# Loads of the next batch ahead of both stores, and another order of work in the first batch, in an attention kernel over 32 images

## The edit

SyncE's loop issues the two loads of x and the load of `tok` ahead of both stores. In the first batch alone: ScalarE rounds the first half of the next x ahead of the exponentials of half 0, and GpSimd splits it ahead of its e_lo tiles; ScalarE rounds, and VectorE splits, the four g tiles of the next batch ahead of the exponentials and of the subtractions of half 1; in the prologue the key bias products stand between the splits of g, and the last of them behind the bias of the output.

```diff
--- before.py
+++ after.py
@@ -263,10 +263,10 @@
             load_tokens(1)
 
             def batch(b):
-                store(b - 1, 0)
                 load(b + 1)
                 sp.wait_ge(xt_lo, HALVES * (b + 1))
                 load_tokens(b + 1)
+                store(b - 1, 0)
                 store(b - 1, 1)
 
             with sp.Fori(0, B // 2 - 1) as i:
@@ -344,12 +344,12 @@
                 if not first:
                     add_residual(b - 1, 0, 1 - par)
                 if first:
+                    split_x(b + 1, 0)
                     pool.wait_ge(e_lo, 1)
                 for c in range(1 if first else 0, CHUNKS):
                     split_p(h, 0, c)
                 if first:
-                    for th in range(HALVES):
-                        split_x(b + 1, th)
+                    split_x(b + 1, 1)
                 for c in range(1, CHUNKS):
                     sum_chunk(h, 0, c)
                 sum_pair(h)
@@ -477,6 +477,7 @@
                 if not first:
                     keep_residual(b, par)
                 if first:
+                    round_x(b + 1, 0)
                     for c in range(CHUNKS):
                         exp_chunk(h, 0, c)
                         round_p(h, 0, c)
@@ -491,16 +492,19 @@
                     if not first and kt == CB:
                         round_p(h, 0, CHUNKS - 1)
                 if not last:
-                    for th in range(HALVES):
+                    for th in range(1 if first else 0, HALVES):
                         round_x(b + 1, th)
                     for th in range(HALVES):
                         round_tokens(b + 1, 1 - par, th)
                     key_bias(b + 1, 1 - par)
+                if first:
+                    for t in range(GT):
+                        round_g(b + 1, t)
                 for c in range(CHUNKS):
                     exp_chunk(h + 1, 1, c)
-                    if 0 < c < CHUNKS - 1 or (c > 0 and last):
+                    if 0 < c < CHUNKS - 1 or (c > 0 and (first or last)):
                         round_p(h + 1, 1, c - 1)
-                if last:
+                if first or last:
                     round_p(h + 1, 1, CHUNKS - 1)
                 else:
                     for t in range(GT):
@@ -692,16 +696,16 @@
             dve.wait_ge(w_cols_ready, 2)
             for t in range(GT):
                 split_g(0, t)
-                if t == CB - 1:
-                    for kt in range(KT // 2):
+                if t >= CB - 1:
+                    for kt in range(2 * (t - CB + 1), 2 * (t - CB + 2)):
                         key_bias_step(0, kt, tok_first, u_first)
-            for kt in range(KT // 2, KT):
-                key_bias_step(0, kt, tok_first, u_first)
+            key_bias_step(0, KT - 2, tok_first, u_first)
             dve.wait_ge(wb_ready, 1)
             nc.vector.reduce_sum(ws[:], wb[:], AX.X).then_inc(ws_ready, 1)
             dve.wait_ge(ws_ready, 1)
             dve.wait_ge(bout_loaded, 16)
             nc.vector.tensor_tensor(fb[:], ws[:], bout[:], ALU.add).then_inc(fb_ready, 1)
+            key_bias_step(0, KT - 1, tok_first, u_first)
 
             def split_wv():
                 dve.wait_ge(wv_full, 1)
@@ -765,6 +769,9 @@
                 if not first:
                     for ob in range(CB):
                         scale_output(b - 1, 1, ob)
+                if first:
+                    for t in range(GT):
+                        split_g(b + 1, t)
                 for c in range(CHUNKS):
                     subtract_max(h + 1, 1, c)
                 if last:
@@ -790,7 +797,7 @@
                         finish_tail(b, par, ob)
                     add_last(b, par)
                 else:
-                    for t in range(GT):
+                    for t in range(0, 0 if first else GT):
                         split_g(b + 1, t)
                     for cb in range(CB):
                         split_u(h, cb)
```

## The program it belongs to

```python
def reference(x, w_in, b_in, w_out, b_out):
    skip = x
    qkv = jnp.einsum('oc,bchw->bohw', w_in, x) + b_in[None, :, None, None]
    q, k, v = jnp.split(qkv, 3, axis=1)
    scores = jnp.einsum('bchw,bcHW->bhwHW', q, k).reshape(b, h, w, h * w) / math.sqrt(c)
    attn = jax.nn.softmax(scores, axis=-1).reshape(b, h, w, h, w)
    att = jnp.einsum('bhwHW,bcHW->bchw', attn, v)
    out = jnp.einsum('oc,bchw->bohw', w_out, att) + b_out[None, :, None, None]
    return out + skip
```

## The kernel as it stood

| | before |
|---|---|
| median of 3 runs | 1836.08 us (1835.8 to 1836.4) |
| profiled execution: time, span | 1835.78 us, 1834.0 us |
| TensorE busy (matmul) | 1772.8 us, 97% |
| GpSimd busy | 1593.6 us, 87% |
| VectorE busy | 1456.9 us, 79% |
| ScalarE busy | 1172.4 us, 64% |
| DMA, mean share of the 16 engines | 16.7% on the main queue |
| idle of GpSimd ahead of e_lo, longest single wait | 15.3 us, in the first batch |

### Profiler output for the unedited kernel

One profiled execution on the slowest core, in us unless ns is written; L12 is line 12 of the kernel. 1 busy time (PEld: TensorE's weight loads), 2 busy tenths in 40 slices (PEclk: granted clock), 3 DMA queues, 4 the chain that ended last, 5 costly groups with the idle time before them and its releaser, 6 DMA issues.

```text
span 1834.0 us, 27553 instructions
## 1 busy us (share of the span) xinstructions
PE 1772.8 (97%) x7732; PEld 1452.6 (79%) x7732; DVE 1456.9 (79%) x2985; ACT 1172.4 (64%) x1505; POOL 1593.6 (87%) x707
## 2 busy tenths in 40 slices
PE   9899999999999999999999999999999999999999
PEld 8678878788787878778787787877878778788787
DVE  7777877778878788787787877878778878778787
ACT  6667566576665766666657666666576665665664
POOL 3999888898989989889888898888898888988896
PEclk9999999999999999999999999999999999999999
DMA  3102212022120221201212112111022120221200
GB/s 124 42 29 70 69 57 67 14 69 69 57 69 12 69 69 58 69 29 52 69 58 69 40 41 69 61 66 67 14 69 69 58 69 12 69 69 58 69 23 35
DMA packets 69847, 102.90 MB, mean 56 GB/s; under 512 B 3328, under 2 KB 36480, under 8 KB 69760
## 3 DMA queue, kind: packets, MB, share of 16 engines
q1 hardware_dynamic: 68944, 101.85, 16.7%
q10 hardware_dynamic: 816, 0.27, 0.1%
HBM read 68.55 MB, written 33.55 MB: 56 GB/s over the span
## 4 chain that ended last, share of the span: by engine, by line
POOL 70%; issue 22%; PE 4%; DVE 1%; ACT 1%; DMA 1%; POOLq 1%; SPq 0%; DVEq 0%; ACTq 0%
POOL e_lo L302 26%; POOL dsum L314 22%; POOL o L326 8%; POOL xt_lo L296 8%; POOL x_lo L288 7%; PE ring L810 2%; PE pv L925 1%; PE ring L883 1%; DMA tok<-in_x_tok 0%; DMA raw<-in_x 0%; POOL dsum L320 0%; ACT s L435 0%; ACT e_hi L442 0%; DVE s L615 0%; POOLq L72 0%
## 5 line engine op out<-in xcount | busy, mean ns | idle before, releaser
L302 POOL TENSOR_TENSOR e_lo<-s,e_hi 128x1024 fp32r<-128x1024 f32 x254 | 603.5, 2405 | 129.6 <-ACT e_hi L442 129.6
L435 ACT ACTIVATE s<-s 128x1024 f32<-128x1024 f32 x256 | 271.0, 1059 | 382.8 <-DVE s L615 378.6
L428 ACT ACTIVATE s<-ring,sk 128x512 f32<-128x512 f32 x512 | 351.6, 694 | 215.4 <-PE ring L810 214.1
L925 PE MATMUL pv<-e_hi,xt_lo 128*128 128x512 f32 x1008 | 392.2, 389 | 0.0
L925 PE MATMUL pv<-e_hi,xt_hi 128*128 128x512 f32 x1008 | 392.1, 389 | 0.0
L925 PE MATMUL pv<-e_lo,xt_hi 128*128 128x512 f32 x1008 | 392.1, 389 | 0.0
L810 PE MATMUL ring<-x_hi,g_lo 128*128 128x512 f32 x1024 | 322.8, 397 | 48.8 <-DVE g_lo L628 48.8
L314 POOL TENSOR_TENSOR dsum<-dsum,s 128x1024 f32<-128x1024 f32 x126 | 303.0, 2404 | 18.1
L810 PE MATMUL ring<-x_hi,g_hi 128*128 128x512 f32 x1024 | 318.4, 392 | 0.0
L810 PE MATMUL ring<-x_lo,g_hi 128*128 128x512 f32 x1024 | 318.1, 392 | 0.0
L615 DVE TENSOR_TENSOR s<-s,mb 128x1024 f32<-128x1024 f32 x256 | 294.9, 1214 | 0.1
(11 more groups left out here) (110 smaller groups left out, 2478.4 us busy)
## 6 DMA issues: line engine op xcount, KB each, us to landing
raw<-in_x SPq DMA_DIRECT2D x64, 512.0 KB, 5.3
out<-o SPq DMA_DIRECT2D x63, 512.0 KB, 2.8
tok<-in_x_tok SPq DMA_DIRECT2D x31, 1024.0 KB, 7.9
s<-in_x_tok SPq DMA_DIRECT2D x1, 1024.0 KB, 8.8
tok<-in_L_conv_w_in SPq DMA_DIRECT2D x1, 512.0 KB, 3.8
tok<-in_L_conv_w_out SPq DMA_DIRECT2D x1, 256.0 KB, 8.9
tok<-in_L_conv_w_in SPq DMA_DIRECT2D x1, 256.0 KB, 7.2
wout_t<-in_w_out_t SPq DMA_DIRECT2D x1, 256.0 KB, 7.3
```

The costliest lines, as they stand in the source:

```text
L302: nc.gpsimd.tensor_tensor(e["lo"][:, part, :], s[j][:, part, :], e["hi"][:, part, :].bitcast(F32), ALU.subtract).then_inc(e_lo, 1)
L428: nc.scalar.activation(s[j][:, kt, :], ring[score_slot(j, kt)][:], ACT.Identity, bias=sk[par][:, kt:kt + 1]).then_inc(scores_out, 1)
L435: nc.scalar.activation(s[j][:, part, :], s[j][:, part, :], ACT.Exp, scale=SCALE).then_inc(exp_done, 1)
L925: last = nc.tensor.matmul(pv[ob][:], xt[par][a][:, kt, ob * P:(ob + 1) * P], e[m_][:, kt, :], start=(kt == 0 and i == 0), stop=(kt == KT - ...
```

## On the chip

The kernel now needs 3.6% less time.

| | before | after |
|---|---|---|
| median | 1835.94 us (4 runs, 1835.19 to 1836.4) | 1769.35 us (4 runs, 1769.18 to 1770.19) |
| ratio to before | | 0.9639, 95% interval 0.9622 to 0.9655 |
| span of the profiled execution | 1834.0 us | 1767.7 us |
| TensorE busy | 1772.8 us, 97% | 1754.7 us, 99% |
| idle of TensorE put down to g_lo | 48.8 us | none |

The kernel is 66.6 us faster, 3.6%.

A forecast was written before the change was run, and what follows sets the result against it. The prediction took TensorE to set the pace, stalled once a batch at the first scores by late g_lo. From 1836 us it took 48 for the loop and 2 for the first batch: 1786 us, between 1774 and 1803.

The forecast's parts named there:

- The chain from the tokens to TensorE: Loop: VectorE's 3.8 us token wait delays maximum to g tiles; removing it ends TensorE's 1.9 us stall a batch at g_lo.
- The landing time: Loop token load: issued at 647.4 instead of 654.9, with the same 8.1 us, tokens land at 655.5, before VectorE asks at 659.2.
- 47 us over fifteen pairs, I take 48, as some issue gaps stay: Loop gain: TensorE's idle share, 3.16 us in two batches, gives 47 us; g_lo waits gave 56 us; 48 was taken.
- "issue" gaps: TensorE in the loop: some gaps put down to issue were expected to stay, so 48 us was taken as the gain.
- a clock term for the first batch: End of first batch: clock at 0.86 and TensorE idle 6.5 of 25 us, both taken away for some 8 us.
- The two batches that the prediction scaled up: Loop: TensorE's idle share of 3.16 us in two batches, scaled to 47 us over fifteen pairs.
- 2 us net: First batch: some 8 us won by g ahead of the exponentials, most coming back as a new wait, 2 us left.
- the giveback: First batch: GpSimd's token split still ends about 82 to 84 us, some 10 us later against TensorE, delaying the next token load.
- GpSimd as the next limit: GpSimd, busy 100.4 of 112.9 us, becomes the limit; each batch loses 0.2 us, about 1842 us; slower by over 0.2%: 0.03.

The follow-up runs named there:

- tokens late: Changed kernel, with the token load also waiting for GpSimd's first e_lo tile of half 0 of the batch: 1851.43 us, ratio 1.0073.
- tokens behind the store: Changed kernel, with the token load moved behind the store of half 0, x loads still ahead of it: 1775.68 us, ratio 0.9663.

## Looking back

### Why the prediction was right in its cause and too small in its size

The main cause is the token wait in the loop, and SyncE's order alone takes it away: with that order alone the kernel took 1768.75 us (0.9625 of the kernel before), as fast as the whole change with 1769.35 us (0.9639); without it, the first-batch and prologue edits took 1839.76 us (1.0013).

**The chain from the tokens to TensorE: right.** The prediction said that VectorE's wait of 3.8 us for the next tokens delays maximum, exponentials and g, that the tokens would land ahead of VectorE's asking, and that TensorE's stall at g_lo would go. After, the tokens land 2.2 to 6.3 us before VectorE asks, and TensorE is busy in 1200.00 of 1200 us, where it had waited for g_lo in all 21 batches. With x loads as early as in the changed kernel and only the tokens (and the stores behind them) held back by one more wait, the time was 1851.43 us: it is the tokens that matter. The chain had between 1 and 2 us to spare: a token wait of 1.2 us cost TensorE 0.2 us a batch, 3.8 us cost 2.3, and 4.2 us cost 2.8. Tokens that land still earlier buy nothing more, as TensorE has no wait left in the loop. The Trainium skill (PSUM — Partial Sum Buffer, section "Engine vs sequencer instructions") says that the queues of ScalarE, VectorE and GpSimd are strictly first in, first out; the trace agrees, since the 3.8 us at one key bias product came ahead of the maximum, which does not use its result.

**The landing time: wrong on the safe side.** The prediction let the token load keep its 8.1 us. The median fell from 7.9 to 5.3 us; with the x loads long landed it was 6.5 us behind a store and 6.0 us just ahead of one, so the x loads are the larger part of the difference and a store beside it a smaller one. The wait was also not the store's doing alone. With x loads ahead of the store and the tokens still behind it, the kernel took 1775.68 us: nine tenths of the gain (61.8 of the 68.7 us that SyncE's order alone gave on the same chip) come without moving the tokens ahead of the store.

**The size, "47 us over fifteen pairs, I take 48, as some issue gaps stay": the step that failed.** The loop gave 66 us, 2.3 us in each of 29 batches. The prediction sized the gain by TensorE's visible idle time. That reading was right as such: the 29 batches before show 46.9 us of it, 40.7 at the g_lo waits and 6.2 at 14 short waits for u_lo (the low part of the product with x by tokens, which the output projection reads). But each stall cost more than the idle time that it shows, and the prediction put the rest, 19 us together, at nothing. It also held the "issue" gaps to be a cost that stays.
- Some 7 us are hidden by the records. A matmul's record lasts 0.389 us, while undisturbed matmuls start 0.2267 us apart, so each of the 43 gaps shows 0.16 us less than it costs. The Trainium skill (Perfetto Trace Analysis, "Tensor Engine Instruction (MATMUL, LD_WEIGHTS)") says that the end of a TensorE instruction is estimated and not observed; the records overlapping by 0.16 us agree with ends that can't be read as idle bounds.
- 6.5 us are the lower clock. At four places of 3.4 us, each just behind a stall of 2.2 us, the granted clock was 0.50 and matmuls started 0.43 us apart. After the change, and with SyncE's order alone, the loop has neither such stalls nor such places; with the tokens held back there were eight places. The prediction had a clock term for the first batch and none for the loop.
- Nearly 6 us are slower matmuls behind the stalls at the full clock (0.73 us for the first two, against 0.62). The two batches that the prediction scaled up, from 600 to 712.9 us, had three gaps and no place at the lower clock: 480 matmuls need 108.8 us, so 4.1 us were lost where 3.16 were idle.
- The "issue" gaps were no cost of issuing. The weight loads showed 9.1 us of them in the stretch of 1200 us. The one at 666.16 us is the same moment at which the matmuls waited for u_lo, and u_lo is split right behind the key bias products that waited for tokens. They went with the token wait.

In TensorE's timelines before, weight loads and matmuls:

```profile
666.16 0.30 PEld L810 LDWEIGHTS ring<-u_hi,wv_lo 128*128 128x128 f32 x2 [0.89 <-issue]
666.19 0.70 PE L810 MATMUL ring<-u_hi,wv_lo 128*128 128x512 f32 x2 [0.50 <-DVE u_lo L650]
```

Both waits of the weight loads together, 39.6 and 9.1 us of 1200, would have given 69 us for a loop of 1690 us. That it comes so near is in part luck: it holds no term for the clock.

**The first batch, "2 us net": a gain was expected and none came, and the giveback had another mechanism.** The prediction expected some 8 us from g ahead of the exponentials, most of it given back. The stall of 6.5 us at g_lo did go, but 6.7 us came in its place in the same batch change, and the clock there is 0.86 as before. The prediction had put the giveback on GpSimd's later token split and a late token load. GpSimd's token split did end later, at 84.6 us against 82.4, but in the changed kernel VectorE never waits for tokens in batch 1: they land 2.0 us before it asks. TensorE waits for a bank of the ring, as ScalarE takes scores out only behind the exponentials that now follow g. Batch 2 starts at 119.5 us, against 119.6 before, and against 118.8 with SyncE's order alone: beside that order the edits of first batch and prologue give nothing and may cost 0.7 us, though that rests on one trace each (the times, 1769.35 and 1768.75 us, are too near to tell). With the old order of SyncE they cost 2.3 us; tokens came 5.2 us late in batch 1 there, but 4.8 us late before too. Which of the first-batch edits costs or gives what was not tried.

**GpSimd as the next limit: it did not happen.** After, it is busy 1104.5 of 1200 us (92%), and TensorE shows no wait for it in the loop.

### What to carry to other kernels

When one engine issues all transfers in order, look at what stands ahead of each load and at what runs beside it, and give the load that heads a chain a moment of its own, ahead of the stores and apart from other loads. Size a stall of TensorE by the distance of batch starts against the number of matmuls times their undisturbed distance, not by idle time in the busy columns. Read the granted clock in stretches of a few us behind each stall, since over 1200 us two falls to 0.50 still print as 1.00, and ask of every "issue" gap which wait sits at the same microsecond. When a batch has one stall left, bringing the awaited tile forward on an in-order engine moves the wait to what was pushed behind it: here 6.5 us at g_lo became 6.7 us at a ring bank.

### What the runs showed of the hardware

The 1 MB token load took 7.9 us from issue to landing with 1 MB of x issued just ahead of it (before), 6.5 us behind a store of 0.5 MB (x ahead, tokens behind it), 6.0 us with that store 0.6 us behind it and x issued over 10 us ahead (tokens late), and 5.3 us behind x loads that had gone out 3.4 to 5 us earlier, with the store 2.5 us or more behind (after).

TensorE's granted clock fell to 0.50 during or just behind stalls. Around the stall of 6.5 to 6.7 us in the first batch change it was 0.50 for 6.8 us in four of the kernels, and for 10.2 us in the two with the first-batch edits alone and with the tokens behind the store; the 25 us around it show 0.86 and 0.80. Behind stalls of 2.2 us it was 0.50 for 3.4 us in 4 of 14 cases before, and 1.00 behind the others. At 0.50 matmuls started 0.43 us apart, at 1.00 0.2267 us. Where the longest stall in the loop was 0.7 us (tokens behind the store), and where there was none (after), it stayed at 1.00.
